# The tail of an edge stage reordered: one chain for the last eight tokens, a seam row copied by VectorE, two token units through PSUM, weights loaded ahead of filters

## The chip, the cores and the metric

The kernel runs on one core of a Trainium2 chip. Its time is the device time of one execution in microseconds, the median of three runs. Engines are called TensorE (PE, with its weight loads PEld), VectorE (DVE), ScalarE (ACT), GpSimd (POOL) and SyncE (SP); SPq and ACTq are the DMA issues of SP and ACT.

## What is computed

Sixteen images of 3 x 256 x 256 go through a block of four steps (the reference, cut):

```python
gray = einsum('bchw,c->bhw', x, w)
h = abs(conv2d(gray, scharr)).sum(axis=1) / 2          # two 3x3 filters, 'SAME'
u = layernorm(layernorm(h)) * gamma + beta
K = einsum('hn,nl->lh', C, S).real                     # one long filter per channel
h = h + causal_conv(u, K) + D * u                      # over the 256 rows of an image
z = layernorm(h)
h = h + bitlinear(silu(bitlinear(z, w_gate)) * bitlinear(z, w_up), w_down)
```

A row of an image is a token of 256 channels; `bitlinear` multiplies activations rounded to 8 bits with weights rounded to -1, 0, 1.

## The kernel before

The kernel is written engine by engine: each engine has a program of its own, in an order written out by hand, and semaphores tie the programs together. A program stands still at a wait until it is met; nothing behind it is taken first. DMAs are issued by SP, and a few small ones by ACT.

The 256 rows of an image lie on 128 partitions in two halves, so `h` is 128 x 32 x 256: 32 tiles, the first 16 the upper halves of the images, the last 16 the lower ones. Two tiles of the same half make a unit; there are 16.

**Edge stage.** For unit u, SP loads the image (L395), ACT and DVE make it gray (L808, L1397, L1402), ACT and POOL split it into two fp16 parts (L816, L622), PE runs 18 matmuls (`edges`, L1013), and DVE (with ACT's help for the first 12 units) adds the absolute values into `h` (`edge_sum`, L1410, L1413), which counts `s_h`. The rows at the seam between the halves need neighbours of both; they are computed apart (`seam_gray`, `seam_taps`, `seam_sum`) and go to a DRAM buffer `seam_rows`. `patch(g)` on ACT (L795 to L802) reads the rows of a group's units back into `h` by a small DMA.

**Tokens.** Units are normalized in groups (`GROUPS`, L40). When a group's units are patched, DVE takes their statistics (`token_stats`, L1424). Then a chain of small operations turns them into scales: `token_chain` on POOL (L598 to L613, operations at L536, L539 and L613) for the first `NG_P` groups, `token_scales` on DVE (L1427 to L1446) for the last. With the scales ACT makes a unit's tokens (`token`, L830 to L846: two activations into a ring slot of `z32`, and a cast to fp16, `zhi`), and POOL subtracts to get the low part (`low_part`, L625 to L628, `zlo`). ACT may start token i when low part i - `ZR` is done. `ZR` is 3 of the 4 slots of `z32`; the last slot belongs to DVE, which does units 11 and 15 on its own (`token`, L1448 to L1463: two scales, a cast, a subtraction).

In the loop over k = 0..15 each engine runs its part of unit k and, at set places (`PATCH_AT`, `STATS_AT`, `CHAIN_AT`, `TOKENS_AT`, L48 to L51), work of the token step. Behind the loop stands the tail:

- POOL (L659 to L677): low parts 4 and 5, the chain of the fourth group, `clear(0)` and `clear(1)` (memsets of parts of two filter slots, L618), the low parts from 6 on, `clear(4)` and `clear(5)`.
- ACT (L879 to L886): tokens 4 and 5, patch 3, tokens 6 to 8, patch 4, the other tokens; then `weight_sum(0)` (L853).
- DVE (L1512 to L1518): the last `edge_sum`, its token of unit 11, the statistics of the last group, its scales, its token of unit 15, `state_products(0)` (L1474).
- SP (L461 to L471): `load_weights(0)`, the store of the filters to DRAM (L463, when `s_kpair` says that they are made), the loads of filter slots 0 to 3 (`load_toeplitz`, L438), weights 1 and 2 (L422; they go where images were, so they wait for the last gray operation), slots 4 and 5.

**Convolution stage.** PE waits for all low parts (L1120, L1121), and then runs 16 groups g of 16 channels: `near(g)` (48 matmuls at L1101 against filter slot g mod 6), `natural(g)` and the products with the states (`state(i)`, L1083 to L1085). ACT evicts (L893) and, between evictions, sums, rounds and takes the signs of the FFN weights (L853, L897, L904). POOL adds states and a bias (L688, L694), DVE adds the result to `h` (L1524). SP refills slot g mod 6 when `near(g)` is done.

**FFN stage.** 32 tiles through gate, up and down products. The change doesn't touch it.

Slot 4 of the filters is a stretch of `toe` that holds ACT's edge maps before (`maps`), so its load waits for the last edge sum; slot 5 is the gray buffer.

Of the kernel before, what the change touches and what calls it, by code (L numbers as in the profile page):

```python
# [9 lines left out]
def build_vit_block(nc, x, scharr, gamma, beta, lam_re, lam_im, c_re, c_im, d_skip, w_gate, w_up, w_down, out):  # L10
# [8 lines left out]
    B, CH, L, H = x.shape  # L19
    P = 128  # L20
    S2 = L // P
# [16 lines left out]
    UG = 4  # L38
    NU = B // 2 * S2
    GROUPS = ((0, 4), (4, 8), (8, 12), (12, 14), (14, 16))  # L40
    NG_A = len(GROUPS)
    NG_P = 4
    CHAIN = 12
    DIRECT = 12
    DVE_TOKENS = (11, 15)
    ACT_TOKENS = tuple(u for u in range(NU) if u not in DVE_TOKENS)
    ZR = UG - 1
    PATCH_AT = {6: 0, 8: 1, 12: 2}  # L48
    STATS_AT = {7: ((0, 0),), 8: ((0, 1),), 9: ((1, 0),), 10: ((1, 1),), 13: ((2, 0), (2, 1)), 15: ((3, 0), (3, 1))}
    CHAIN_AT = {8: 0, 10: 1, 13: 2}  # L50
# [11 lines left out]
    TS = 6  # L62
# [22 lines left out]
    with ctx:  # L85
# [33 lines left out]
        chain_bank = bank[4]  # L119
        gray_bank = bank[4].rearrange("p (b w) -> p b w", b=2)  # L120
        slot32 = [toe[:, i * BLOCKS:(i + 1) * BLOCKS] for i in range(TS - 1)] + [gray_b[:, :]]
# [115 lines left out]
        s_seamd = sem("s_seamd")  # L237
        s_patch = [sem(f"s_patch{i}") for i in range(NG_A)]
# [148 lines left out]
        def _(sp):  # L387
# [36 lines left out]
            def load_toeplitz(i):  # L424

                if i == TS - 2:
                    sp.wait_ge(s_h, NU)
                elif i == TS - 1:  # L430
                    sp.wait_ge(s_glo, NU)
                elif i >= TS:
                    sp.wait_ge(s_near, i - TS + 1)
                pairs = CG // CR
                for p0, count in ((0, P), (P // 2, P // 2)):
                    first = filters[i * pairs:(i + 1) * pairs, p0:p0 + 1, 0:1, 0:1]
                    src = bass.AP(first.tensor, first.offset, [[2 * CR, P // 2], [2 * CR * 2 * P, pairs], [1, 2 * CR * count]])
                    sp.dma_start(toe_slot[i % TS][p0:p0 + P // 2, :, 0:count].rearrange("p j l c e -> p j (l c e)"), src)\  # L438
                        .then_inc(s_toe[i % TS], 16)
# [21 lines left out]
            load_weights(0)  # L461
# [4 lines left out]
            for i in range(TS - 2):  # L466
                load_toeplitz(i)
            for i in (1, 2):
                load_weights(i)
            for i in (TS - 2, TS - 1):  # L470
                load_toeplitz(i)  # L471
# [38 lines left out]
        def _(pool):  # L510
# [150 lines left out]
            token_chain(3)  # L661
# [3 lines left out]
            pool.wait_ge(s_zlo, 6)  # L665
# [4 lines left out]
            for i in range(6, len(ACT_TOKENS)):  # L670
                low_part(i)
# [113 lines left out]
        def _(act):  # L785
# [9 lines left out]
            def patch(g):  # L795

                a, b = GROUPS[g]
                s = a // (NU // 2)
                act.wait_ge(s_h, b)
                act.wait_ge(s_seamd, 16)  # L800
                row, first = (P - 1) * (1 - s), 2 * a - B * s
                act.dma_start(h[row:row + 1, 2 * a:2 * b, :], seam_rows[s:s + 1, first:first + 2 * (b - a), :]).then_inc(s_patch[g], 16)  # L802

# [61 lines left out]
            for k in range(TAIL):  # L865
                if 1 <= k <= DIRECT:
                    magnitudes(k - 1)
                if k == 1:
                    act.wait_ge(s_angle, 1)
                    nc.scalar.activation(ang[:, 3], ang[:, 2], ACT.Sin).then_inc(s_sin, 1)  # L870
                if k + 2 < NU:
                    high_gray(k + 2)
                if k + 3 < NU:
                    red(k + 3)
                if k in PATCH_AT:
                    patch(PATCH_AT[k])
                if k in TOKENS_AT:
                    token(TOKENS_AT[k])
# [3 lines left out]
            for i in range(6, 9):  # L882
                token(i)
            patch(4)
            for i in range(9, len(ACT_TOKENS)):
                token(i)  # L886
# [314 lines left out]
        def _(dve):  # L1201
# [213 lines left out]

            def token_stats(g, half):
                a, b = GROUPS[g]
                count = b - a
                if half == 0:
                    dve.wait_ge(s_patch[g], 16)  # L1420
                    if g >= 2:
                        dve.wait_ge(s_nrp, g - 1)
                for i in range(count // 2 * half, count // 2 * (half + 1)):
                    ins = V.bn_stats(st[:, g % 2, i, :], h[:, tokens_of(a + i), :].rearrange("p t w -> p w t"))  # L1424
                ins.then_inc(s_st, 1)
# [22 lines left out]
            def token(i):  # L1448
# [5 lines left out]
                for j in range(2):  # L1454
                    n = 2 * (u - GROUPS[g][0]) + j
                    ins = V.tensor_scalar(z32[:, ZR, j, :], h[:, 2 * u + j, :], nr[:, g % 3, 1, n:n + 1], nr[:, g % 3, 3, n:n + 1],
                                          ALU.mult, ALU.add)
                ins.then_inc(s_zd, 1)
                dve.wait_ge(s_zd, i + 1)
                V.tensor_copy(zhi[:, tokens_of(u), :], z32[:, ZR]).then_inc(s_zhd, 1)  # L1460
                dve.wait_ge(s_zhd, i + 1)
                V.tensor_tensor(zlo[:, tokens_of(u), :], z32[:, ZR], zhi[:, tokens_of(u), :], op=ALU.subtract).then_inc(s_zlod, 1)
# [17 lines left out]
            for k in range(TAIL):  # L1480
# [29 lines left out]
                if k == 15:  # L1510
                    filter_states()
            edge_sum(NU - 1)  # L1512
            token(0)
            for half in range(2):
                token_stats(NG_A - 1, half)
            token_scales(NG_A - 1)
            token(1)
# [185 lines left out]
```

## Time and profile before

| | us |
|---|---|
| runs | 299.31, 299.37, 299.11; median 299.31 |
| profiled execution | 299.12, its span 297.3 |
| PE busy | 231.3 (78% of the span) |
| DVE busy | 226.4 (76%) |
| POOL busy | 195.0 (66%) |
| ACT busy | 175.2 (59%) |
| chain that ended last, by engine | DVE 30%, POOL 24%, issue 17%, PE 11%, ACT 7%, SPq 6% |

The edge stage takes about the first 83 us, the convolution stage lies between 100 and 165 us, the FFN stage behind it. Times in rows are from the start of the span. In a timeline or a list of waits, "[0.86 <-DVE st]" says how long the engine was idle before, and what ended that. A share of busy time is an average over stages that have different limits, so the stage of the change is read by itself.

### The profile page before, as it was taken

To read this page: it belongs to the slowest core of one execution; us is meant where nothing else is said; L and a number is where in the kernel's file an instruction comes from. 1 tells how busy PE (TensorE), PEld (TensorE's weight loads), DVE (VectorE), ACT (ScalarE), POOL (GpSimd) and SP (SyncE) were. 2 spreads that over 40 slices of the span, in tenths; PEclk is the share of its full clock that TensorE was granted. 3 is DMA by queue.
4 is the path that set the end of the run, shared out by engine and by line. 5 is a ranking of instruction groups with operands and counts; after the bars stand their busy time and mean duration, and the time that the engine had idled before them with its cause. 6 is when DMAs were issued, how large, how long until landed. Compare 5 with 4: busy or idle time off the path is not lost.

```text
span 297.3 us, 5452 instructions
## 1 busy us (share of the span) xinstructions
PE 231.3 (78%) x1840; PEld 133.9 (45%) x1840; DVE 226.4 (76%) x407; ACT 175.2 (59%) x291; POOL 195.0 (66%) x322
## 2 busy tenths in 40 slices
PE   0599969899913599798888276489699778979974
PEld 0144425344401376575677123246356444646642
DVE  4759999997855767465452889789879978979992
ACT  5535444489548614929384346576687479657740
POOL 7551842479888899965680013866786788587771
PEclk9999999999986599999999869959979999999999
DMA  6989937370099999999953000334427452645767
GB/s 209 261 229 298 300 112 214 113 243 1 36 218 218 328 217 219 208 220 217 195 96 74 0 0 1 71 71 70 108 42 172 107 107 64 149 106 121 155 154 206
DMA packets 80234, 44.07 MB, mean 148 GB/s; under 512 B 44621, under 2 KB 79821, under 8 KB 80207
## 3 DMA queue, kind: packets, MB, share of 16 engines
q1 hardware_dynamic: 80200, 43.74, 64.4%
q8 instruction: 12, 0.20, 0.3%
q14 instruction: 12, 0.10, 0.1%
q10 hardware_dynamic: 10, 0.03, 0.0%
HBM read 29.31 MB, written 4.49 MB: 114 GB/s over the span
## 4 chain that ended last, share of the span: by engine, by line
DVE 30%; POOL 24%; issue 17%; PE 11%; ACT 7%; SPq 6%; DMA 4%; POOLq 0%; ACTq 0%; DVEq 0%
POOL toe L743 6%; PE psum L1101 4%; DVE z L1474 4%; POOL h L759 3%; DVE ptm L1611 3%; POOL zlo L628 3%; DMA img<-in_x_dram 3%; DVE psum L1397 3%; POOL fr L539 3%; DVE st L1424 2%; DVE toe L1607 2%; DVE gray_b L1402 2%; DVE h L1410 2%; POOL nr L539 2%; PE psum L1115 2%
## 5 line engine op out<-in xcount | busy, mean ns | idle before, releaser
L1013 PE MATMUL psum<-mixed,bparts 128*128 128x512 f16 x288 | 66.3, 389 | 14.6 <-POOL mixed L622 10.9
L1013 PEld LDWEIGHTS psum<-mixed,bparts 128*128 128x128 f16 x288 | 28.0, 99 | 50.8 <-issue 19.7
L743 POOL TENSOR_SCALAR toe<-toe,ptm 128x1024 f16<-128x1024 f32 x31 | 34.7, 1121 | 21.4 <-DVE ptm L1623 19.4
L946 ACT ACTIVATE raw<-psum,gsc 128x1024 f32<-128x1024 f32 x32 | 35.5, 1110 | 18.4 <-POOL gsc L736 8.1
L1607 DVE TENSOR_TENSOR toe<-psum,raw 128x1024 f32<-128x1024 f32 x30 | 36.6, 1219 | 10.3 <-ACT raw L946 8.9
L1160 PE MATMUL psum<-wgT,mixed 128*128 128x512 bf16 x128 | 35.6, 403 | 10.7 <-ACT mixed L934 10.6
L1611 DVE TENSOR_REDUCE ptm<-toe 128x1 f32<-128x1024 f32 x30 | 36.4, 1212 | 0.5
L1524 DVE SCALAR_TENSOR_TENSOR h<-psum,ksc,h 128x512 f32<-128x512 f32 x16 | 14.6, 912 | 28.6 <-PE psum L1115 24.3
L1160 PE MATMUL psum<-wuT,mixed 128*128 128x512 bf16 x128 | 35.5, 403 | 0.0
L622 POOL TENSOR_TENSOR mixed<-gray_b,mixed 128x512 f16<-128x512 f32 x16 | 18.1, 1133 | 24.3 <-ACT mixed L816 24.2
L1179 PE MATMUL psum<-wdT,toe 128*128 128x256 f16 x256 | 34.1, 277 | 0.0
L1101 PE MATMUL psum<-toe,zhi 128*32 128x128 f16 x448 | 26.6, 325 | 6.1 <-POOL zlo L628 6.1
L694 POOL TENSOR_TENSOR h<-h,bias 128x512 f32<-128x512 f32 x16 | 28.8, 1841 | 0.0
L1101 PEld LDWEIGHTS psum<-toe,zhi 128*32 128x32 f16 x448 | 23.6, 235 | 10.1 <-POOL zlo L628 7.0
L1179 PEld LDWEIGHTS psum<-wdT,toe 128*128 128x128 f16 x256 | 25.5, 100 | 3.0
L816 ACT ACTIVATE mixed<-gray_b 128x512 f16<-128x512 f32 x16 | 10.1, 630 | 23.2 <-DVE gray_b L1402 23.2
L1160 PEld LDWEIGHTS psum<-wgT,mixed 128*128 128x128 bf16 x128 | 12.0, 102 | 22.9 <-ACT mixed L934 13.8
L1101 PE MATMUL psum<-toe,zlo 128*32 128x128 f16 x224 | 22.1, 319 | 0.0
L1160 PEld LDWEIGHTS psum<-wuT,mixed 128*128 128x128 bf16 x128 | 13.2, 103 | 17.0 <-issue 2.7
L926 ACT ACTIVATE mixed<-img,xsc 128x256 f16<-128x256 f32 x32 | 16.2, 507 | 7.1 <-DVE xsc L1554 7.1
L759 POOL TENSOR_TENSOR h<-h,mixed 128x256 f32<-128x256 f32 x28 | 20.0, 726 | 0.5
L842 ACT ACTIVATE z<-h,nr 128x256 f32<-128x256 f32 x28 | 15.1, 587 | 8.0 <-POOL zlo L628 8.0
(229 smaller groups left out, 491.2 us busy)
## 6 DMA issues: line engine op xcount, KB each, us to landing
img<-in_x_dram SPq DMA_DIRECT2D x16, 768.0 KB, 6.5
toe<-filters SPq DMA_DIRECT2D x14, 512.0 KB, 9.7
out_dram<-h SPq DMA_DIRECT2D x32, 128.0 KB, 2.0
toe<-filters SPq DMA_DIRECT2D x14, 256.0 KB, 10.1
raw<-in_L_ffn_w_gate_dram SPq DMA_DIRECT2D x1, 1024.0 KB, 7.3
img<-in_L_ffn_w_up_dram SPq DMA_DIRECT2D x1, 1024.0 KB, 12.0
img<-in_L_ffn_w_down_dram SPq DMA_DIRECT2D x1, 1024.0 KB, 14.7
gray_b<-filters SPq DMA_DIRECT2D x2, 512.0 KB, 10.5
```

Source lines behind the costliest of these rows:

```text
L622: pool.tensor_tensor(gparts[:, u % PS, 1, :, 1:H + 1], gray[:, u % GS], gparts[:, u % PS, 0, :, 1:H + 1], op=ALU.subtract).then_inc(s_glo, 1)
L694: pool.tensor_tensor(h[:, t, ch], h[:, t, ch], bias[:, s:s + 1, ch].broadcast_to((P, B, UC)), op=ALU.add).then_inc(s_hb, 1)
L743: pool.tensor_scalar(pq[:, n % QR, :], prod[:, n % PR, :], ptm[:, 2, n % TR:n % TR + 1], HMAGIC, op0=ALU.mult, op1=ALU.add).then_inc(s_pq, 1)
L759: pool.tensor_tensor(h[:, n, :], h[:, n, :], ysb[:, n % YR, :], op=ALU.add).then_inc(s_out, 1)
L926: nc.scalar.activation(xq[:, c % 2:c % 2 + 1, :], cen_slots(r + c // GT, c % GT, 1), ACT.Copy, bias=HMAGIC, scale=xsc[:, bass.ds(n, 1)]).t ...
L946: nc.scalar.activation(gate[:, c % 2].rearrange("p (j n) -> p j n", j=2), psum[:, 0:2, :], ACT.Silu, scale=gsc[:, 0, bass.ds(n, 1)]).then_ ...
L1013: last = T.matmul(dst, bparts[:, bp, 3 * o + dx, :], gparts[:, u % PS, gp, :, dx:dx + H], start=(dx + i == 0), stop=(dx + i == 4))
L1101: last = T.matmul(psum[32 * j:32 * j + NT, 4 + g % 2, P * q:P * q + P], z[:, 0:NT, g * CG + c], blocks[:, c // CR, :, c % CR, e], start=(k ...
L1160: last = T.matmul(bank[b0 + j], xT[:, c % 2, k, :], w[:, k, IC // 2 * j:IC // 2 * (j + 1)], start=(k == 0), stop=(k == KC - 1))
L1179: last = T.matmul(dst, pT[:, c % QR, o, :], wdT[:, o, :], start=False, stop=(o == IC - 1))
L1607: V.tensor_tensor(prod[:, n % PR].rearrange("p (j n) -> p j n", j=2), psum[:, 2 + 2 * (n % 2):4 + 2 * (n % 2), :], gate[:, n % 2].rearrang ...
L1611: V.tensor_reduce(ptm[:, 0, n % TR:n % TR + 1], prod[:, n % PR, :], axis=AX.X, op=ALU.max, apply_absolute_value=True).then_inc(s_am, 1)
```

## The change

The last two groups become one of four units, whose scales come from DVE; POOL has a chain less, and the chain of the third group (units 8 to 11) comes behind low part 5. DVE's own units are 14 and 15, so ACT's 14 tokens are units 0 to 13, and ACT's ring has all four slots; DVE's two units go through a PSUM bank in place of the fourth slot. The seam rows of units 14 and 15 aren't patched by a DMA behind the edge sums: ACT loads them early into a free part of slot 4, and DVE copies them. SP loads the three weights ahead of the filters' store.

```diff
-    GROUPS = ((0, 4), (4, 8), (8, 12), (12, 14), (14, 16))
-    NG_P = 4
-    DVE_TOKENS = (11, 15)
-    ZR = UG - 1
-    STATS_AT = {7: ((0, 0),), 8: ((0, 1),), 9: ((1, 0),), 10: ((1, 1),), 13: ((2, 0), (2, 1)), 15: ((3, 0), (3, 1))}
-    CHAIN_AT = {8: 0, 10: 1, 13: 2}
+    GROUPS = ((0, 4), (4, 8), (8, 12), (12, 16))
+    NG_P = 3
+    ROW_UNITS = (14, 15)
+    DVE_TOKENS = (14, 15)
+    ZR = UG
+    STATS_AT = {7: ((0, 0),), 8: ((0, 1),), 9: ((1, 0),), 10: ((1, 1),), 13: ((2, 0), (2, 1)), 15: ((3, 0),)}
+    CHAIN_AT = {8: 0, 10: 1}
...
+        z_bank = bank[5].rearrange("p (j w) -> p j w", j=2)
+        row_at = (TS - 2) * BLOCKS + 2 * 2 * H
+        seam_row = toe[0:1, row_at:row_at + 2 * len(ROW_UNITS) * H].rearrange("p (t w) -> p t w", w=H)
...
@@ SP: load_toeplitz @@
                 if i == TS - 2:
                     sp.wait_ge(s_h, NU)
+                    sp.wait_ge(s_rowc, len(ROW_UNITS))
...
@@ SP: the tail @@
-            load_weights(0)
+            for i in range(3):
+                load_weights(i)
             sp.wait_ge(s_kpair, 1)
             sp.dma_start(filters.rearrange("p l c e -> p (l c e)"), kpair.rearrange("p l c e -> p (l c e)")).then_inc(s_kd, 16)
             sp.wait_ge(s_kd, 16)
             sp.wait_ge(s_seamd, 16)
-            for i in range(TS - 2):
-                load_toeplitz(i)
-            for i in (1, 2):
-                load_weights(i)
-            for i in (TS - 2, TS - 1):
+            for i in range(TS):
                 load_toeplitz(i)
...
@@ POOL: the tail @@
             low_part(4)
             low_part(5)
-            token_chain(3)
+            token_chain(2)
+            for i in range(6, 10):
+                low_part(i)
             pool.wait_ge(s_nrp, NG_P)
             pool.wait_ge(s_kpair, 1)
             pool.wait_ge(s_seamd, 16)
-            pool.wait_ge(s_zlo, 6)
+            pool.wait_ge(s_zlo, 10)
             pool.wait_ge(s_glo, NU)
             clear(0)
             clear(1)
             pool.wait_ge(s_zero, 4)
-            for i in range(6, len(ACT_TOKENS)):
+            for i in range(10, len(ACT_TOKENS)):
                 low_part(i)
...
@@ ACT: patch @@
                 a, b = GROUPS[g]
+                b = min(b, ROW_UNITS[0])
...
+            def load_row():
+                act.wait_ge(s_seamd, 16)
+                act.dma_start(seam_row, seam_rows[S2 - 1:S2, 2 * ROW_UNITS[0] - B:, :]).then_inc(s_row, 16)
...
@@ ACT: the loop @@
                     patch(PATCH_AT[k])
+                if k == 12:
+                    load_row()
...
@@ ACT: the tail @@
             patch(3)
-            for i in range(6, 9):
-                token(i)
-            patch(4)
-            for i in range(9, len(ACT_TOKENS)):
+            for i in range(6, len(ACT_TOKENS)):
                 token(i)
...
@@ DVE @@
+            def seam_copy(i):
+                u = ROW_UNITS[i]
+                if i == 0:
+                    dve.wait_ge(s_row, 16)
+                dve.wait_ge(s_h, u + 1)
+                V.tensor_copy(h[0:1, tokens_of(u), :], seam_row[:, 2 * i:2 * i + 2, :]).then_inc(s_rowc, 1)
...
@@ DVE: token_stats @@
+                if half and b > ROW_UNITS[0]:
+                    dve.wait_ge(s_rowc, len(ROW_UNITS))
...
@@ DVE: token @@
-                    ins = V.tensor_scalar(z32[:, ZR, j, :], h[:, 2 * u + j, :], nr[:, g % 3, 1, n:n + 1], nr[:, g % 3, 3, n:n + 1],
+                    ins = V.tensor_scalar(z_bank[:, j, :], h[:, 2 * u + j, :], nr[:, g % 3, 1, n:n + 1], nr[:, g % 3, 3, n:n + 1],
-                V.tensor_copy(zhi[:, tokens_of(u), :], z32[:, ZR]).then_inc(s_zhd, 1)
+                V.tensor_copy(zhi[:, tokens_of(u), :], z_bank).then_inc(s_zhd, 1)
-                V.tensor_tensor(zlo[:, tokens_of(u), :], z32[:, ZR], zhi[:, tokens_of(u), :], op=ALU.subtract)
+                V.tensor_tensor(zlo[:, tokens_of(u), :], z_bank, zhi[:, tokens_of(u), :], op=ALU.subtract)
...
@@ DVE: the loop and the tail @@
                 if k == 15:
                     filter_states()
+                    seam_copy(0)
             edge_sum(NU - 1)
-            token(0)
-            for half in range(2):
-                token_stats(NG_A - 1, half)
+            seam_copy(1)
+            token_stats(NG_A - 1, 1)
             token_scales(NG_A - 1)
-            token(1)
+            for i in range(len(DVE_TOKENS)):
+                token(i)
             state_products(0)
```

## Rows read from the trace of the kernel before

**Rows 1.** Waits of TensorE, 99 to 168 us: us in total, times, longest.
```profile
PE psum L1115 <- ACT mixed L893: 6.8, 6, 1.4
PE psum L1101 <- POOL zlo L628: 6.1, 1, 6.1
```

**Rows 2.** The chain that ended last, 97 to 168 us: start, us, what.
```profile
98.55 1.54 POOL zlo L628
...
100.14 1.89 PE psum L1101 x39
```

**Rows 3.** Timeline of POOL: start, us, operation, count, idle before.
```profile
74.98 0.20 POOL L536 TENSOR_SCALAR nr<-st 128x8 f32<-128x8 f32 x1 [0.86 <-DVE st L1424]
...
79.14 3.39 POOL L628 TENSOR_TENSOR zlo<-z,zhi 128x512 f16<-128x512 f32 x3
82.61 0.20 POOL L536 TENSOR_SCALAR nr<-st 128x8 f32<-128x8 f32 x1
...
86.98 1.84 POOL L618 MEMSET toe<- 64x1024 f32 x2
88.90 4.49 POOL L628 TENSOR_TENSOR zlo<-z,zhi 128x512 f16<-128x512 f32 x4
```

**Rows 4.** Timeline of ScalarE and its DMA issues (ACTq).
```profile
75.33 1.08 ACT L842 ACTIVATE z<-h,nr 128x256 f32<-128x256 f32 x2
...
76.50 0.20 ACTq L802 DMA_DIRECT2D h<-seam_rows  x1
80.39 1.09 ACT L842 ACTIVATE z<-h,nr 128x256 f32<-128x256 f32 x2 [3.32 <-POOL zlo L628]
...
84.86 0.20 ACTq L802 DMA_DIRECT2D h<-seam_rows  x1
90.14 1.09 ACT L842 ACTIVATE z<-h,nr 128x256 f32<-128x256 f32 x2 [4.71 <-POOL zlo L628]
...
96.74 1.08 ACT L842 ACTIVATE z<-h,nr 128x256 f32<-128x256 f32 x2
```

**Rows 5.** Timeline of VectorE.
```profile
70.65 0.69 DVE L1402 SCALAR_TENSOR_TENSOR gray_b<-img,psum 128x512 f32<-128x512 f32 x1
...
80.15 1.30 DVE L1424 BATCH_NORM_STATS2 st<-h 128x6 f32<-128x512 f32 x2
...
82.91 1.22 DVE L1413 TENSOR_REDUCE h<-psum 128x512 f32<-128x1024 f32 x1 [0.38 <-PE psum L1013]
84.05 0.73 DVE L1456 TENSOR_SCALAR z<-h,nr 128x256 f32<-128x256 f32 x2
84.81 0.43 DVE L1460 CAST zhi<-z 128x512 f16<-128x512 f32 x1
...
91.93 1.31 DVE L1424 BATCH_NORM_STATS2 st<-h 128x6 f32<-128x512 f32 x2 [5.96 <-DMA h<-seam_rows]
...
95.74 1.15 DVE L1456 TENSOR_SCALAR z<-h,nr 128x256 f32<-128x256 f32 x2
96.92 1.42 DVE L1460 CAST zhi<-z 128x512 f16<-128x512 f32 x1
```

**Rows 6.** DMA issues of SP, 40 to 168 us: the filters' store, the first filter loads.
```profile
78.45 0.34 SPq L463 DMA_DIRECT2D filters<-kpair  x1
80.48 8.39 SPq L438 DMA_DIRECT2D toe<-filters  x8
```

**Rows 7.** Busy time by stretch: us, PE, PEld, DVE, ACT, POOL, PEclk, DMA share, GB/s.
```profile
59.40:65.00 5.60, 5.60 (x28) 2.56 (x27) 5.50 (x13) 4.50 (x9) 4.14 (x8) 1.00 0.98 319
72.80:78.40 5.60, 5.60 (x28) 2.47 (x27) 5.22 (x11) 4.17 (x8) 4.33 (x8) 1.00 0.00 1
```

**Rows 8.** VectorE's line L1474: count, ns min/median/max, first and last start.
```profile
L1474 DVE TENSOR_TENSOR img<-psum,state_c x6: 673/1270/1925, 99.1 to 111.0; 128x512 f32<-128x512 f32 x6
```

**Rows 9.** DMA issues (KB each, median us to landing), and landings of line L438.
```profile
img<-in_L_ffn_w_down_dram SPq DMA_DIRECT2D x1, 1024.0 KB, 14.7
...
DMA to landing us min/median/max: 4.8/9.8/13.3
```

More of the change, by code:

```diff
@@ L237, in build_vit_block @@
         s_seamd = sem("s_seamd")
+        s_row = sem("s_row")
+        s_rowc = sem("s_rowc")
         s_patch = [sem(f"s_patch{i}") for i in range(NG_A)]
@@ L1459, in token @@
                 dve.wait_ge(s_zd, i + 1)
-                V.tensor_copy(zhi[:, tokens_of(u), :], z32[:, ZR]).then_inc(s_zhd, 1)
+                V.tensor_copy(zhi[:, tokens_of(u), :], z_bank).then_inc(s_zhd, 1)
                 dve.wait_ge(s_zhd, i + 1)
-                V.tensor_tensor(zlo[:, tokens_of(u), :], z32[:, ZR], zhi[:, tokens_of(u), :], op=ALU.subtract).then_inc(s_zlod, 1)
+                V.tensor_tensor(zlo[:, tokens_of(u), :], z_bank, zhi[:, tokens_of(u), :], op=ALU.subtract).then_inc(s_zlod, 1)
                 dve.wait_ge(s_zlod, i + 1)
```

## The prediction

> **What bounds the kernel now.** I read the waits first, then the chain, then the timeline of each engine in the stretch where the edge stage hands over to the convolution stage. The waits of TensorE behind 99 us are two lines [rows 1]: one stall of 6.1 us ahead of the first convolution matmul (L1101), ended by POOL's last `zlo` (L628), and six short ones on ScalarE's evictions. No convolution matmul waits for filters. The chain says the same [rows 2]: POOL's last low part, 98.55 us, then near(0) at 100.14 us. So what the tail of the edge stage saves or loses before 100.14 us moves all that comes behind, one for one, while nothing else becomes last.
>
> Why is the last low part so late? POOL works through an order written by hand [rows 3]: the chain of the third group from 74.98 (free since 74.12), low parts 3 to 5 at 79.14, the chain of the fourth group at 82.61, two clears at 86.98, and only then low part 6 at 88.90. A chain takes 4.2 to 4.3 us. ScalarE has a ring of three slots and stands twice for POOL [rows 4]: token 6 starts at 80.39 after 3.32 idle, token 9 at 90.14 after 4.71. From 90.14 on five tokens run at 1.65 us each (90.14 to 96.74 is four periods). VectorE has its own hole [rows 5]: the statistics of the last group start at 91.93 after 5.96 us for the patch that ScalarE issued at 84.86 [rows 4], 7.07 us for 4 KB, beside filter loads that began at 80.48 [rows 6].
>
> **The change, part by part.** *POOL.* One of two late chains goes, the other comes behind low part 5, and the ring grows to four, so that token 6 needs low part 2 only. Token 5 starts at 75.33 and token 6 follows at 76.98, token 7 at 78.63. POOL, free at 74.12, does low part 3 to 75.3, part 4 when its token is cast (75.42) to 76.6, part 5 at 77.07 (75.33 + 1.65 + 0.09) to 78.2. Then the chain, 4.2: 82.4. Four low parts at 1.12 (4.49 for four): 86.9. Two clears, 1.9: 88.8. Four low parts: 93.3. ScalarE beside it: token 8 waits for the chain, 82.45; at 1.65 token 13 starts at 90.7, is cast at 92.4, and its low part ends at 93.6. POOL's new wait for ten low parts, ahead of the clears, is for its own work, and the clears end where they ended. Both engines meet at 93.6; near(0) could start at 93.65 where it started at 100.14: 6.5 us.
>
> *VectorE.* Statistics of units 12 and 13 at 80.15 as before, if the patch has come; the filters' states end at 82.53 (82.91 less 0.38 idle). The first seam copy, 1 x 512, is put between them and edge_sum(15), which waited 0.38 for TensorE. No row shows a copy of one partition: I bound it by the cast of 512 elements, 0.43 alone and 1.42 beside POOL [rows 5], and take 0.43, since POOL then runs the short operations of its chain. It costs 0.05. edge_sum(15) ends at 84.1, second copy 84.6, statistics 1.31: 85.9, scales 2.5 (93.24 to 95.74): 88.4. Were both copies held, 90.4. ScalarE, whose tokens 12 and 13 both wait for these scales now (with the weight sum L853 and the first eviction queued behind), has no use for them before 89.05, so the value taken costs nothing and the upper one 1.35. VectorE's own two tokens start at 88.4. Alone the scales take 0.73 and the cast 0.43, beside POOL 1.15 and 1.42 [rows 5]; the subtraction I price by L1474, the same operation on as many elements, at 0.67 alone [rows 8]. Through PSUM the scale keeps 0.73; the cast reads PSUM, between 0.43 and L1474's 0.67, and L1474 reads there too: I take 0.67. About 2.2 each with the semaphores: 92.8, under 93.6. With the subtraction held as the longest of L1474 [rows 8], 1.93 instead of 0.67, they end at 95.3.
>
> *The lock.* VectorE and POOL do hold each other up: POOL's last low part took 1.53 where four took 4.49 [rows 2, 3], 0.4 more, where VectorE's own token ran [rows 5]. The two subtractions of the new tail lie in POOL's last four low parts; the subtraction has one input in PSUM, and L1474, which has too, still spreads from 0.67 to 1.93 [rows 8]. So POOL loses 0 to 1.4 (twice a whole 0.67) there, and with two copies held 2.2 at most; I take 2 x 0.4 = 0.8, by the row of the last low part. near(0): 94.4, a gain of 5.7. The Trainium skill, "SBUF — State Buffer", section "Who interferes with whom", says that a VectorE instruction with at most one SBUF input outside the two-port modes does not contend with GpSimd, while an SBUF-to-SBUF copy does. By that rule the subtractions would cost POOL nothing and near(0) would start at 93.65; the spread of L1474 speaks against it for an operation with its second input in SBUF.
>
> *Row load and waits.* Units 14 and 15 need no patch. Their 4 KB are asked for behind the third patch, ahead of four tokens on ScalarE, so by 70.4 (75.33 less three periods), before the weights start: nothing. SP's new wait ahead of slot 4 (second seam copy, 84.6) has slots 4 and 5 queued behind it; the eight issues of slots 0 to 3 took 8.39 us from 80.48 [rows 6], so SP reaches it later than that: nothing.
>
> *Weights.* SP may load them once the last gray operation is done, 71.34 [rows 5], and DMA is idle then (0.00 from 72.8 to 78.4) [rows 7]. 2.1 MB at the 319 GB/s of the loads at 59.4 to 65 [rows 7] are 6.6 us: from some 72.8 to 79.4. Each of the two is issued ahead of the filters' store at 78.45, which lands 2.0 us later [rows 6] and may slip by 1 us. The first slot's two loads then go out by 82.5 and land after 4.8 us (the shortest) to 9.8 (the median) [rows 9], so by 92.3 at the latter, ahead of near(0). Taking 2.1 MB out of the loads gains nothing, as no matmul waits for them. What the move can cost is the patch of units 12 and 13, issued at 76.50 [rows 4] into this stream: 2.0 us (the store) to 7.07 (the last patch): 78.5 to 83.6, with its user at 80.15, so 0 to 3.4 us. I take 0, because the stream has drained by 79.4.
>
> **Sum.** The profiled execution took 299.12 us, 297.3 of them span. 299.12 - 5.7 = 293.4; the median of the runs is 0.2 above that execution, so 293.6. 0.2% is 0.6 us, about what a measurement of this kernel can tell from no change.
>
> **Rivals.** *The patch is held by the weights.* It lands at 83.6: statistics, copies, last edge sum and scales slip by 3.4 to 91.9, ScalarE's two tokens and POOL's low part end at 96.4 (91.9 + 3.3 + 1.15), VectorE's own at 96.3 to 98.8. near(0) at 96.4 to 98.8, near 97.1 with half of the holding: 296.3, and less where the patch is late by less. For it: the last patch, beside loads that fill the DMA, took 7.07 us. Against: that stream never paused, this one ends after 6.6 us. The Trainium skill, "DMA: Bandwidth & Descriptors", section "Issuing engines are not separate DMA queues", says that transfers of all issuing engines interleave on the same 16 DMA engines; the 7.07 us agree with it.
>
> *The filters come too late: slower.* Weights now stand ahead of the filters' store in SP's queue. Its place is near(0) waiting for slot 0 in place of POOL. If the second weight, issued near 72, takes the 14.7 us that it took before [rows 9], the store lands at 88.7 and slot 0, at the longest landing of 13.3 [rows 9], at 102.0: 301.2. It decides from 100.14 on. Against: 14.7 and 13.3 were measured on a saturated DMA, and here it starts idle.
>
> *No lock at all.* near(0) at 93.65 or, with a chain as undisturbed as its steps allow, half a microsecond before: 292.3 to 292.8.
>
> *Nothing changes.* The stage behind 100.14 could have a bound of its own, the saturated loads. Against: no matmul waited for them [rows 1].
>
> **How the numbers follow.** The forecast, near(0) at 93.65 to 95.9 (6.5 to 4.3 us gained, 292.8 to 295.1), has 0.66; the held patch, 295.2 to 298, 0.16; no lock 0.10; no change 0.04; late filters 0.04. The first three are faster: 0.92; same 0.04, slower 0.04. A range from 291.8 to 296.9 leaves out the last two cases, the upper end of the held patch and gains above 7.5 us: under 2 in 10.
>
> **What would show it.** In the changed profile: ScalarE without the 3.32 and 4.71 idle, one stop for the moved chain near 80.3 to 82.4; POOL with one chain in the tail and the clears near 87; VectorE without the 5.96 wait, statistics of the last half near 85; its PSUM scales and casts below 0.8 each beside POOL; weights issued near 71.5; near(0) near 94.4 and everything behind earlier by the same. A wait of VectorE for `seam_rows` near 80 shows the held patch; a wait of L1101 for slots shows the late filters. I am wrong if near(0) moves and the end doesn't, or if VectorE ends last by over 2 us.

## The result and the profile after

The changed kernel took 293.67 us (median of 4 runs, 293.60 to 294.69), the kernel before beside it 299.21 (4 runs, 298.80 to 299.37): a ratio of 0.9825, 95% interval 0.9801 to 0.9849. Its profiled execution took 293.64, with a span of 291.8.

In this execution the edge stage ran 0.82 us later as a whole: its last gray operation starts at 71.47 where it started at 70.65 before [rows 5]. So places in the tail are compared by their distance from that operation, and a "place of before" below is a time less 0.82. That shift belongs to the execution and not to the change: the same operation starts at 71.76 in e2, a kernel of before with one move, and at 70.53 in e10, a changed one.

The waits of the changed kernel, 72 to 101 us (us in total, times, longest), the first convolution matmul, and the first operation of the FFN stage on VectorE:

```profile
PE psum L1111 <- DVE zlo L1482: 7.6, 1, 7.6
...
ACT z L853 <- POOL nr L617: 1.9, 1, 1.9
```

```profile
95.00 0.41 PE L1111 MATMUL psum<-toe,zhi 128*32 128x128 f16 x4 [7.60 <-DVE zlo L1482]
```

```profile
161.05 1.41 DVE L1581 BATCH_NORM_STATS2 fst<-h 128x6 f32<-128x256 f32 x4
```

near(0) starts 23.53 us behind the last gray operation (95.00 - 71.47), before 29.49 (100.14 - 70.65): 5.96 earlier. The stage from near(0) to the FFN stage takes 66.05; before, the same operation started at 166.14, 66.00 behind near(0). And 291.8 - 161.05 = 130.75 are left, against 297.3 - 166.14 = 131.16. So the 5.5 us of the span are 5.96 from the tail, 0.05 lost and 0.41 won behind it, and 0.82 given to a later start. The tail is the whole gain. TensorE now waits for VectorE's last low part, which ends 0.05 us behind POOL's.

POOL's timeline, changed kernel:

```profile
79.50 0.38 POOL L540 TENSOR_SCALAR nr<-st 128x8 f32<-128x8 f32 x1
...
83.31 4.89 POOL L632 TENSOR_TENSOR zlo<-z,zhi 128x512 f16<-128x512 f32 x4
88.44 1.84 POOL L622 MEMSET toe<- 64x1024 f32 x2 [0.23 <-POOL zlo L632]
90.36 4.49 POOL L632 TENSOR_TENSOR zlo<-z,zhi 128x512 f16<-128x512 f32 x4
94.99 2.51 POOL L622 MEMSET toe<- 64x1024 f32 x1
```

One chain (79.50 to 83.36, 3.86) instead of two [rows 3], four low parts, the clears, four low parts; the last ends at 94.85. ScalarE and its DMA issues:

```profile
70.67 0.26 ACTq L813 DMA_DIRECT2D toe<-seam_rows  x1
70.98 1.09 ACT L853 ACTIVATE z<-h,nr 128x256 f32<-128x256 f32 x2 [0.27 <-issue]
...
77.61 0.20 ACTq L809 DMA_DIRECT2D h<-seam_rows  x1
...
83.39 1.09 ACT L853 ACTIVATE z<-h,nr 128x256 f32<-128x256 f32 x2 [1.92 <-POOL nr L617]
...
91.64 1.08 ACT L853 ACTIVATE z<-h,nr 128x256 f32<-128x256 f32 x2
```

The stops of 3.32 and 4.71 [rows 4] are gone; one of 1.92 for the moved chain is left. VectorE:

```profile
71.47 0.69 DVE L1412 SCALAR_TENSOR_TENSOR gray_b<-img,psum 128x512 f32<-128x512 f32 x1
...
80.97 1.29 DVE L1444 BATCH_NORM_STATS2 st<-h 128x6 f32<-128x512 f32 x2
...
83.27 0.40 DVE L1432 COPY h<-toe 1x512 f32<-1x512 f32 x1
83.73 1.23 DVE L1423 TENSOR_REDUCE h<-psum 128x512 f32<-128x1024 f32 x1
84.99 1.08 DVE L1432 COPY h<-toe 1x512 f32<-1x512 f32 x1
86.11 1.30 DVE L1444 BATCH_NORM_STATS2 st<-h 128x6 f32<-128x512 f32 x2
...
89.98 0.99 DVE L1476 TENSOR_SCALAR psum<-h,nr 128x256 f32<-128x256 f32 x2
91.00 0.69 DVE L1480 CAST zhi<-psum 128x512 f16<-128x512 f32 x1
...
94.21 0.69 DVE L1482 TENSOR_TENSOR zlo<-psum,zhi 128x512 f16<-128x512 f32 x1
94.93 2.22 DVE L1494 TENSOR_TENSOR img<-psum,state_c 128x512 f32<-128x512 f32 x1
```

No statistics wait for a patch. The first copy starts 0.04 ahead of low part 6 (83.31) and takes 0.40; the second starts while low part 7 runs (84.65 to 85.80) and takes 1.08. Low parts 6 and 8, which each start while a copy is on VectorE, take 1.37 and 1.33 where an undisturbed one takes 1.15, so the four take 4.89 where four take 4.49. The tokens through PSUM run beside POOL's last four low parts, and neither side is stretched: 0.99, 0.69 and 0.69, and 4.49. VectorE ends at 94.90, POOL at 94.85. SP's issues:

```profile
72.19 0.37 SPq L428 DMA_DIRECT2D img<-in_L_ffn_w_up_dram  x1
72.60 0.58 SPq L428 DMA_DIRECT2D img<-in_L_ffn_w_down_dram  x1
80.03 0.34 SPq L471 DMA_DIRECT2D filters<-kpair  x1
82.06 12.16 SPq L445 DMA_DIRECT2D toe<-filters  x10
```

The weights are on their way by 73.2 and landed 5.9 and 8.2 us after issue. Counted from the last gray operation, the filters' store and the first filter loads go out 0.76 later than in [rows 6] (8.56 against 7.80, and 10.59 against 9.83). The weights ahead of the store are not the reason: in e2, which has them there, the store stands at 7.80, and in e1, which has not, at 8.57. The store waits for VectorE's last operation on the filters (L1393, a subtraction of two SBUF inputs), which takes 1.49 here beside POOL's low part 5 and took 0.73 before, beside the chain. In e6, with the chain back in its place, it takes 0.73, and the store goes out at 7.81. near(0) doesn't feel it: it waits for no slot.

### The profile page after: what moved, and what is told of

The parts are those of the page before. It is cut to its first block, busy times and chain, and to the rows that moved or that the text cites. A ratio compares the mean times of both kernels' runs of the same rounds, so it can differ in the third digit from the quotient of the medians.

```text
span 291.8 us, 5444 instructions
## 1 busy us (share of the span) xinstructions
PE 229.3 (79%) x1840; PEld 132.9 (46%) x1840; DVE 228.4 (78%) x409; ACT 175.6 (60%) x291; POOL 190.6 (65%) x314
## 3 DMA queue, kind: packets, MB, share of 16 engines
HBM read 29.31 MB, written 4.49 MB: 116 GB/s over the span
## 4 chain that ended last, share of the span: by engine, by line
DVE 28%; POOL 23%; issue 18%; PE 10%; ACT 9%; SPq 6%; DMA 4%; POOLq 0%; ACTq 0%; DVEq 0%
POOL toe L749 7%; POOL zlo L632 4%; POOL h L765 3%; DVE ptm L1632 3%; PE psum L1111 3%; DMA img<-in_x_dram 3%; DVE z L1494 3%; POOL fr L543 3%; DVE psum L1407 2%; ACT img L864 2%; DVE toe L1628 2%; DVE gray_b L1412 2%; DVE h L1420 2%; PE psum L1125 2%; DVE st L1444 2%
## 5 line engine op out<-in xcount | busy, mean ns | idle before, releaser
L1023 PE MATMUL psum<-mixed,bparts 128*128 128x512 f16 x288 | 67.0, 391 | 14.6 <-POOL mixed L626 10.8
L1170 PE MATMUL psum<-wgT,mixed 128*128 128x512 bf16 x128 | 34.7, 395 | 11.1 <-ACT mixed L944 10.9
L1170 PE MATMUL psum<-wuT,mixed 128*128 128x512 bf16 x128 | 34.6, 395 | 0.0
L700 POOL TENSOR_TENSOR h<-h,bias 128x512 f32<-128x512 f32 x16 | 27.5, 1752 | 0.0
L1170 PEld LDWEIGHTS psum<-wgT,mixed 128*128 128x128 bf16 x128 | 11.7, 100 | 23.1 <-ACT mixed L944 14.5
L903 ACT ACTIVATE mixed<-psum 128x512 f32<-128x512 f32 x16 | 9.5, 629 | 16.6 <-PE psum L1111 16.6
```

Of the source, the lines that this page charges most:

```text
L700: pool.tensor_tensor(h[:, t, ch], h[:, t, ch], bias[:, s:s + 1, ch].broadcast_to((P, B, UC)), op=ALU.add).then_inc(s_hb, 1)
L1023: last = T.matmul(dst, bparts[:, bp, 3 * o + dx, :], gparts[:, u % PS, gp, :, dx:dx + H], start=(dx + i == 0), stop=(dx + i == 4))
L1170: last = T.matmul(bank[b0 + j], xT[:, c % 2, k, :], w[:, k, IC // 2 * j:IC // 2 * (j + 1)], start=(k == 0), stop=(k == KC - 1))
```

## The experiments

near(0) is counted from the start of the last gray operation; the stage runs from near(0) to the first statistics of the FFN stage. Kernels of a block ran on one chip with the kernel before.

| kernel | median us (range, runs) | ratio to before (95%) | near(0) | stage |
|---|---|---|---|---|
| before | 298.95 (298.0 to 300.17, 23) | | 29.49 | 66.00 |
| e1 weights back | 294.23 (293.89 to 294.83, 5) | 0.9832 (0.9807 to 0.9857) | 23.56 | 67.86 |
| e2 weights alone | 298.92 (298.54 to 299.32, 12) | 0.9995 (0.998 to 1.0011) | 29.15 | 65.55 |
| e3 tokens in SBUF | 296.51 (295.45 to 296.51, 5) | 0.9898 (0.9871 to 0.9924) | 27.30 | 65.19 |
| e4 late patch | 298.07 (297.13 to 299.17, 12) | 0.996 (0.9943 to 0.9977) | 28.80 | 66.23 |
| before | 299.33 (298.57 to 300.81, 11) | | | |
| e5 changed kernel | 293.10 (292.63 to 294.01, 6) | 0.9786 (0.9763 to 0.981) | 23.54 | 66.00 |
| e6 chain in the loop | 293.66 (293.15 to 294.67, 6) | 0.9805 (0.9782 to 0.9829) | 23.55 | 65.90 |
| e7 row load on SP | 294.08 (293.54 to 295.21, 6) | 0.9825 (0.9799 to 0.9851) | 24.55 | 65.67 |
| e8 seam by reduction | 293.14 (292.68 to 293.99, 6) | 0.9793 (0.9768 to 0.9818) | 23.26 | 65.97 |
| before | 299.24 (298.42 to 300.29, 11) | | | |
| e9 changed kernel | 293.92 (292.63 to 294.23, 5) | 0.9814 (0.979 to 0.9838) | 23.55 | 66.32 |
| e10 = e1 | 295.65 (294.05 to 297.4, 6) | 0.989 (0.9857 to 0.9923) | 23.55 | 67.39 |
| e11 = e1 and 0.66 MB | 294.80 (294.42 to 295.38, 4) | 0.986 (0.9837 to 0.9884) | 23.53 | 67.66 |
| e12 ring of three | 293.09 (292.76 to 293.35, 5) | 0.9798 (0.9778 to 0.9818) | 23.54 | 66.18 |

near(0) and the stage come from the one profiled execution of each kernel (that of before is the one shown ahead of the prediction). They repeat far better than times: three executions of the changed kernel have near(0) at 23.53 to 23.55 and the stage at 66.00 to 66.32, while the medians differ by 0.8.

### e5 and e9: the changed kernel again

No edit. They are what the kernels beside them are measured against.

> The changed kernel again, on the chip of the next three, as their yardstick: 293.7 within 0.5, near(0) about 14.3 us behind the end of the third-last VectorE edge sum before the tail, as in its profile.

> The changed kernel once more, for the comparison with the three kernels beside it. Expected: 293.0 to 293.8 us, near(0) 23.5 us behind the start of the last gray operation, the stage from near(0) to the first statistics of the FFN stage 66.0 us, no convolution matmul waiting for filters.

The places in e9 came as expected (23.55, 66.32, and no matmul waiting for filters), the times just missed their ranges: 293.10 lies 0.6 below the first measurement, 293.67, and 293.92 0.1 above the upper end of 293.8. So times of the same kernel differ by 0.8 from block to block.

### e3: the last two units' tokens in SBUF

```diff
-    ZR = UG
+    ZR = UG - 1
...
-                    ins = V.tensor_scalar(z_bank[:, j, :], ...
+                    ins = V.tensor_scalar(z32[:, UG - 1, j, :], ...
-                V.tensor_copy(zhi[:, tokens_of(u), :], z_bank)
+                V.tensor_copy(zhi[:, tokens_of(u), :], z32[:, UG - 1])
-                V.tensor_tensor(zlo[:, tokens_of(u), :], z_bank, ...
+                V.tensor_tensor(zlo[:, tokens_of(u), :], z32[:, UG - 1], ...
```

> The changed kernel with VectorE's two units through the fourth slot of the SBUF ring, as before, in place of PSUM; ScalarE's ring has three slots again. Theory (two-port operations in SBUF and POOL's operations shut each other out; those through PSUM don't): scales and cast take up to 1.2 and 1.4 instead of 1.0 and 0.69 and the subtraction and POOL's low parts hold each other, so near(0) starts 0.7 to 1.7 later: 294.4 to 295.4. Rival (lock negligible here): scales 0.73 and cast 0.43 alone are shorter than through PSUM, so 293.0 to 293.7.

near(0) came 3.8 us later (27.30 against 23.54), over twice the 0.7 to 1.7 expected, and the time rose by 2.8 (296.51 against 293.67, measured in another block); the stage behind near(0) was 0.8 shorter. VectorE, and then POOL, in e3:

```profile
89.14 1.68 DVE L1476 TENSOR_SCALAR z<-h,nr 128x256 f32<-128x256 f32 x2
90.86 1.26 DVE L1480 CAST zhi<-z 128x512 f16<-128x512 f32 x1
92.15 1.52 DVE L1482 TENSOR_TENSOR zlo<-z,zhi 128x512 f16<-128x512 f32 x1
93.71 2.22 DVE L1476 TENSOR_SCALAR z<-h,nr 128x256 f32<-128x256 f32 x2
95.96 1.14 DVE L1480 CAST zhi<-z 128x512 f16<-128x512 f32 x1
97.13 0.69 DVE L1482 TENSOR_TENSOR zlo<-z,zhi 128x512 f16<-128x512 f32 x1
97.86 2.70 DVE L1494 TENSOR_TENSOR img<-psum,state_c 128x512 f32<-128x512 f32 x2
```

```profile
89.52 5.17 POOL L632 TENSOR_TENSOR zlo<-z,zhi 128x512 f16<-128x512 f32 x4
94.83 0.95 POOL L622 MEMSET toe<- 64x1024 f32 x1
95.72 1.09 POOL L622 MEMSET gray_b<- 64x1024 f32 x1
100.73 1.26 POOL L694 TENSOR_TENSOR mixed<-img 128x512 f32<-128x512 f32 x1 [3.92 <-DVE img L1494]
```

The same six instructions take 8.68 us (89.14 to 97.82) where through PSUM they take 4.92 (89.98 to 94.90); POOL's four low parts take 5.17 instead of 4.49. The last subtraction starts when POOL's memsets are over (96.81) and takes 0.69, as through PSUM. The ring, which this kernel shortens too, has no part in that: e12.

### e12: the ring of three alone

```diff
-    ZR = UG
+    ZR = UG - 1
```

> ScalarE's ring has three slots as in the kernel before; all else is the changed kernel. Token i then waits for low part i - 3 instead of i - 4. From the trace of the control: token 7 would wait for low part 4 and token 8 for low part 5, while ScalarE waits anyway for the moved chain at token 8, and behind it POOL's clears stand between low parts 9 and 10, so token 13 waits for low part 10, which ends at 91.5 where token 13 starts at 90.5 in the changed kernel: 0 to 1.1 us at near(0). My theory: 0.3 to 1.1 us, as VectorE, which isn't touched, ends 0.05 us behind POOL now and POOL would end behind it. Rival (VectorE's tokens alone set near(0)): 0.0. By times 0 to 1.1 us above the control.

The 0.3 to 1.1 us did not come: near(0) is at 23.54, in the control at 23.55. The expectation had misread the control, where token 13 starts at 91.78 and not at 90.5, so that low part 10, done at 91.65, holds nothing up; in e12 token 13 starts in the same place. The fourth slot is worth nothing by itself, so e3's 3.8 us are those of PSUM against SBUF alone.

### e4: the last four units' rows by a late patch

```diff
-                act.dma_start(seam_row, ...
+                act.wait_ge(s_h, NU)
+                act.dma_start(h[0:1, 2 * ROW_UNITS[0]:, :], ...
...
-                if k == 12:
-                    load_row()
...
-            for i in range(6, len(ACT_TOKENS)):
+            for i in range(6, 9):
+                token(i)
+            load_row()
+            for i in range(9, len(ACT_TOKENS)):
...
-                    seam_copy(0)
...
-            seam_copy(1)
```

The rows of units 14 and 15 come by a DMA behind the last edge sum, as before; the copies are gone.

> The changed kernel with the rows of units 14 and 15 patched by a DMA of ScalarE behind the last edge sum, as in the kernel before (issued behind token 8), and without the two copies of VectorE. Theory: the DMA meets the filter loads and takes some 7 us, the scales that two tokens of ScalarE and both of VectorE wait for come near 96, near(0) near 101: 299 to 300.5, the whole gain gone. Rival (POOL's order and the missing chain carry the gain): under 296.

ScalarE's issue, VectorE's statistics and POOL's next to last low part:

```profile
84.60 0.20 ACTq L813 DMA_DIRECT2D h<-seam_rows  x1
```

```profile
90.98 1.30 DVE L1445 BATCH_NORM_STATS2 st<-h 128x6 f32<-128x512 f32 x2 [6.42 <-DMA h<-seam_rows]
```

```profile
96.68 1.15 POOL L631 TENSOR_TENSOR zlo<-z,zhi 128x512 f16<-128x512 f32 x1 [4.38 <-ACT zhi L857]
```

The wait of 5.96 [rows 5] is back, as 6.42, and since one chain now serves four units, ScalarE and POOL stand still behind it as well. near(0) is 5.26 later than in the changed kernel, and of the gain of near 2% of the time 0.4% is left. At 298.07 it came better than the 299 to 300.5 expected, and not under the 296 of the rival. With the late patch, then, the merged groups keep 0.69 of the 5.96 us at near(0); what the early rows would bring with the five groups of before was not tried. The Trainium skill, "DMA: Bandwidth & Descriptors", section "Issuing engines are not separate DMA queues", has transfers of all issuing engines interleave on the same 16 DMA engines; these 4 KB, 6.4 us on their way beside SP's filter loads, agree.

### e6: the chain of the third group in the loop

```diff
-    CHAIN_AT = {8: 0, 10: 1}
+    CHAIN_AT = {8: 0, 10: 1, 13: 2}
...
-            token_chain(2)
```

> The changed kernel with POOL's chain of the third group back in the loop, ahead of low part 3, where it stood before. Theory (what helps on POOL is the chain that is gone, not where the other stands): POOL has the same work without a gap, token 7 waits for low part 3 instead of token 8 for the chain; low part 13 ends within 0.5 of the changed kernel, and the time is its yardstick's within 0.4. Rival (the place of the chain is what frees ScalarE): 2 us or more slower.

near(0) is at 23.55, as in the control; the time is 0.56 above it, a little over the 0.4 expected, with intervals that overlap. POOL runs low parts 3 to 9 in one go instead and meets its clears in the same place. Where the chain stands is no part of the gain at near(0).

### e7 and e8: the row load and the copies

```diff
-                if k == 12:
-                    load_row()
...
+            sp.wait_ge(s_seamd, 16)
+            sp.dma_start(seam_row, ...
```

> The changed kernel with the seam row loaded by SP, ahead of the weights, in place of ScalarE. Theory: ScalarE's tokens 2 to 7 and POOL's chain come 0.3 earlier, the issue and the 0.27 idle behind it; VectorE's tokens, which ended at the same time as POOL's last low part, then end last, so the kernel gains 0 to 0.3. Rival: POOL alone sets the end of the tail, and the whole 0.3 is gained.

ScalarE does save the 0.3 us, but near(0) came 1.0 later, against 0 to 0.3 earlier expected. VectorE and ScalarE in e7:

```profile
82.69 1.25 DVE L1428 COPY h<-toe 1x512 f32<-1x512 f32 x1
...
85.11 1.25 DVE L1428 COPY h<-toe 1x512 f32<-1x512 f32 x1
```

```profile
90.26 1.09 ACT L851 ACTIVATE z<-h,nr 128x256 f32<-128x256 f32 x2 [0.99 <-DVE nr L1461]
```

Counted from the last gray operation, POOL's chain starts 0.3 earlier but ends only 0.1 earlier, as its second operation takes 1.97 instead of 1.66 beside VectorE's subtraction on the filters. VectorE's cast before that, now beside low part 5, takes 1.42 instead of 0.45, and the first copy starts 0.15 later. That reverses an order that was close: in the changed kernel the first copy started 0.04 ahead of low part 6, here it starts 0.18 behind it, and it, too, takes 1.25. The scales come 0.99 after ScalarE is ready for token 12. So I took the copies out of the way:

```diff
-                V.tensor_copy(h[0:1, tokens_of(u), :], seam_row[:, 2 * i:2 * i + 2, :])
+                src = seam_row[:, 2 * i:2 * i + 2, :].rearrange("p t (w o) -> p (t w) o", o=1)
+                V.tensor_reduce(h[0:1, ...].rearrange("p t w -> p (t w)"), src, axis=AX.X, op=ALU.add)
```

The reduction over one element moves the same row.

> The changed kernel with the two seam copies written as a sum over one element (tensor_reduce), which has one SBUF input and no two-port mode. Theory (the second copy took 1.08 in place of 0.40 because POOL's low part ran, and held POOL's next): both take some 0.6, POOL's low parts 6 to 9 end 0.4 sooner, VectorE's scales 0.2 to 0.3 sooner, near(0) 0.2 to 0.4 sooner: 293.4 against the yardstick's 293.7. Rival (the 1.08 has another cause, such as the one partition): the second still takes over 1.

VectorE and POOL in e8:

```profile
82.83 0.67 DVE L1433 TENSOR_REDUCE h<-toe 1x512 f32<-1x512 f32 x1
...
84.66 0.67 DVE L1433 TENSOR_REDUCE h<-toe 1x512 f32<-1x512 f32 x1
```

```profile
82.89 3.39 POOL L632 TENSOR_TENSOR zlo<-z,zhi 128x512 f16<-128x512 f32 x3
86.44 1.16 POOL L632 TENSOR_TENSOR zlo<-z,zhi 128x512 f16<-128x512 f32 x1 [0.17 <-ACT zhi L857]
```

Both take 0.67 beside POOL, whose four low parts lose nothing (3.39 and 1.16). near(0) is 0.28 earlier, as expected (0.2 to 0.4). By time it can't be told from the control, 293.14 against 293.10, so no version here is shown to beat the changed kernel.

### e1, e2, e10 and e11: where the weights are loaded

e1 and e10 undo the move in the changed kernel; e2 makes it alone in the kernel before.

```diff
-            for i in range(3):
-                load_weights(i)
+            load_weights(0)
...
-            for i in range(TS):
+            for i in range(TS - 2):
+                load_toeplitz(i)
+            for i in (1, 2):
+                load_weights(i)
+            for i in (TS - 2, TS - 1):
```

> The changed kernel with the second and third weight loaded where they were before (behind filter slot 3). Theory: no convolution matmul waits for filters, so the place of the weights is worth nothing: 293.7 within 0.4, near(0) starts as in the changed kernel. Rival 1: taking 2 MB out of the filter loads is part of the gain: 294.5 or more, with a wait of L1111 for a slot. Rival 2: the patch of units 12 and 13 was held by the weights: VectorE's statistics start earlier here, and the kernel is faster than 293.3.

> The kernel before with nothing changed but the weights, loaded ahead of the filters' store. Theory: same as before, 299.2 within 0.5; the last patch still meets filter loads and VectorE still stands some 6 us for it. Rival: relief of the DMA in the convolution stage pays by itself, 298.5 or less; or the store of the filters slips and costs more than 0.5.

In the kernel before the move is worth nothing that twelve runs can tell: 0.9995 (0.998 to 1.0011). In e1 the tail is untouched (23.56), but the stage behind it takes 67.86, outside everything measured with the weights ahead (65.19 to 66.32), and near(14) and near(15) wait 0.60 and 1.46 for filters, where the theory had no such wait. By time e1 could not be told from the first measurement of the changed kernel, so it was run again beside a control, and once with more bytes:

> The kernel of e1 once more, beside the control: two weights (2.1 MB) loaded behind slot 3 again. Theory one (the filter loads are a stream that runs without a break, and near(15) waits for its end once near(0) starts 6 us earlier): near(0) as in the control, the stage 67.5 to 68.2 us instead of 66.0, the time 1.0 to 2.0 us above the control. Theory two (the long stage of e1 was an accident of one execution, and the weights' place is worth nothing, as the prediction had it): stage 66.0, time within 0.5 us of the control.

```diff
+            sp.dma_start(pad[:, :]..., w_up.rearrange("(o p) n -> p o n", p=P)[:, 0:5]).then_inc(s_pad, 16)
             for i in (TS - 2, TS - 1):
```

> As e10, and behind the two weights five eighths of one weight (0.66 MB) are loaded once more into a free buffer that nothing reads: work added to the stream alone. At the 200 GB/s that the stream moved at 80 to 160 us in e1, 0.66 MB are 3.3 us. Theory one, the stream's end binds already in e10, so all of it shows: 2.5 to 3.5 us above e10, 4 to 5.4 above the control, with near(15) and probably near(14) waiting for slots. Theory two (the loads only slow what runs beside them, by a share of their bytes): 0.6 us above e10. Theory three (the weights' place is worth nothing): within 0.5 us of the control.

e10: stage 67.39, 1.07 more than the control, and 1.7 us slower (295.65 against 293.92; the intervals of the ratios don't meet). The waits of TensorE's line L1114, `near`, in e10 (the numbers 14 and 15), then in e11 (4, 14, 15), and the waits of SP in the control and in e10, 80 to 165 us:

```profile
152.23 0.40 PE L1114 MATMUL psum<-toe,zhi 128*32 128x128 f16 x4 [0.57 <-DMA toe<-filters]
...
156.73 0.42 PE L1114 MATMUL psum<-toe,zhi 128*32 128x128 f16 x4 [1.53 <-DMA toe<-filters]
```

```profile
111.99 0.41 PE L1118 MATMUL psum<-toe,zhi 128*32 128x128 f16 x4 [1.58 <-DMA toe<-filters]
...
152.81 0.41 PE L1118 MATMUL psum<-toe,zhi 128*32 128x128 f16 x4 [0.17 <-DMA toe<-filters]
...
157.35 0.41 PE L1118 MATMUL psum<-toe,zhi 128*32 128x128 f16 x4 [1.53 <-DMA toe<-filters]
```

```profile
SPq L479 <- ACT img L914: 14.5, 2, 11.1
...
SPq L445 <- PE psum L1111: 2.7, 4, 1.4
```

```profile
SPq L445 <- PE psum L1114: 3.7, 4, 1.5
SPq L482 <- ACT img L917: 2.0, 1, 2.0
```

With the weights ahead SP has time: it waits 14.5 us for ScalarE to finish the signs that it transposes (15.0 in the kernel before, where near(0) starts later). With the weights behind slot 3 that shrinks to 2.0, and the last loads come late for near(15). Two transposes stand ahead of them in SP's order, and their issue holds SP for 7.14 and 8.82 us in e10, for 4.45 and 4.87 in the control; the last load goes out at 147.84 instead of 140.94. It isn't TensorE's clock: the granted clock was 0.99 of the full 2.4 GHz over e10's stage and 0.97 over the control's. So theory one holds in its direction: what bounds the end of the stage there is the filter loads. It fell in its measure: 0.66 MB more brought 0.27 us of stage instead of 2.5 to 3.5, and no longer time (294.80, below e10, whose runs spread over 3.4 us). The loads aren't a stream without a break: SP waits 3.7 us in e10 for slots to come free, and 0.9 in e11, so that a late load is partly caught up: the last one goes out only 0.45 later in e11 (148.29). What a byte costs there stays open. So does how much of the late loads in e1 and e10 is due to the filters' store, which the moved chain makes 0.76 later there too.

## Why the prediction was right, and where not

The time was 293.6 by the prediction and 293.67 on the chip, and near(0), 94.4 predicted, came at 95.00 - 0.82 = 94.18, mainly for the reasons named: the late chain and the patch's wait are gone. The ring's fourth slot, which the prediction counts with them, has no part in it (e12). Of its steps:

- **POOL and ScalarE, 93.6 before the lock.** The order came as drawn, one stop for the chain, the chain 3.86 instead of 4.2. POOL ended at 94.85, place of before 94.03.
- **The lock, 0.8 at the two subtractions: failed in its place.** It is 0 there. The four low parts beside them take the 4.49 of [rows 3]. The 1.53 from which the 0.4 was taken lay beside a subtraction with both inputs in SBUF. Reading the spread of L1474 [rows 8] as a lock was the mistake: in e3 an operation of that line (L1494 there) starts at 97.86 and the pair takes 2.70 while POOL stands idle from 96.81 to 100.73. The rule that the prediction cited against itself (the Trainium skill, "SBUF — State Buffer", section "Who interferes with whom") held: through PSUM 4.92 us for two units, through SBUF 8.68. By that rule the seam copy, SBUF to SBUF, is one that can be held, and the second was. POOL lost 0.2 to each copy (4.89 against 4.49 for four low parts), and e8 gives both back.
- **VectorE's copies at 0.43 each and tokens at 2.2: mis-sized.** The copies were priced low because POOL would be at the short operations of its chain, but by the prediction's own sum the chain is over at 82.4 and low parts run behind it. The second copy took 1.08, so the scales came 0.76 later than 88.4 (89.98 - 0.82 = 89.16). The tokens took 2.46 each, the pair of scales into PSUM 0.99 instead of 0.73. VectorE ended at 94.08 (94.90 - 0.82) where 92.8 was forecast, level with POOL. That the upper price of the copies "costs 1.35" was the right warning: e7, with both held, lost 1.0.
- **The row load, "nothing": 0.3 us of ScalarE** (the issue of 0.26 and the idle 0.27 behind it). What it cost at near(0) e7 doesn't show, as there the first copy is held as well.
- **The patch beside the weights, 0: right.** Issued at 77.61, its user at 80.97 doesn't wait, though the second weight landed only at 80.8 (place of before 80.0, against 79.4). The filters' store did slip, by 0.76 of the 1 us allowed, but because of the moved chain, not of the weights; near(0) waits for no slot.
- **The weights' move "gains nothing": failed.** True of the kernel before (e2), where near(0) starts so late that the loads are ahead. Once near(0) is 6 us earlier, leaving the weights behind slot 3 would have given back 1.1 to 1.9 us of the stage. The rival "nothing changes" had named this bound; it took a sixth to a third of the gain where the move was undone. The trace of before shows it as slack that a gain uses up (SP waits 15.0 us for ScalarE's signs), not as a wait of TensorE.

Two errors, the lock (0.8 too much) and VectorE (1.3 too little), met in the tie of the two engines. That the sum came within 0.2 us of near(0), closer than its terms, is luck. The parts are not additive: without the early rows 5.3 us are lost, without PSUM 3.8, without the moved weights 1.1 to 1.9, and the gain is 5.96 in all; the chain's place and the ring's fourth slot are worth nothing by themselves at near(0). Not tried alone are the clears behind four more low parts and VectorE's units 14 and 15 in place of 11 and 15.

## What to carry to other kernels

When a stage is pulled forward, check for each resource that ran ahead of it how much lead it had, since a transfer that nobody waited for becomes the next bound when its user comes earlier. Where VectorE and GpSimd work from SBUF side by side on the critical path, try VectorE's intermediate in PSUM, and price even a one-partition SBUF copy as held: here 1.08 to 1.25 us instead of 0.40. And compare executions by distances inside the stage; near(0) repeated to 0.02 us where medians differed by 0.8.

## What was not expected of the hardware

VectorE's products with one input in PSUM (L1494) took 2.10 us instead of 0.69 with POOL idle (e3, at 97.86), and POOL's clear at 94.99, just as near(0) starts, 2.51, where in e3, ahead of near(0) at 97.93, the same clear took 0.95. ScalarE's weight sum (L864) took 3.39 from 93.28 on, and 1.89 in e3, where it is over before near(0). All three are slow where near(0) runs on TensorE; what couples them was not tried and stays open. And moving a 4 KB DMA issue off ScalarE, 0.3 us less work, made the kernel's tail 1.0 us longer (e7).
